# Moving seven in-place multiplies by the output-norm gain from VectorE to GpSimd in a two-layer gated cross-attention kernel

**Profile.** The page is one execution under the profiler, slowest core; times in us unless marked ns, Lnnn a source line. Parts: engine busy times, 40 slices in busy tenths (PEclk is TensorE's granted clock), DMA queues, the critical chain, the costliest instruction groups (busy, mean ns, idle before and its releaser), DMA issues. The chain is left out here.

```text
span 1278.6 us, 30823 instructions
## 1 busy us (share of the span) xinstructions
PE 1179.6 (92%) x11604; PEld 844.3 (66%) x11660; DVE 1094.9 (86%) x1717; ACT 1001.6 (78%) x1727; POOL 821.7 (64%) x1306
## 2 busy tenths in 40 slices
PE   4699999999999999999998999999889999488898
PEld 3367777777777777777774566666767777254387
DVE  3488989899999998898888899998657999879977
ACT  1288888888878787788876999999555777789895
POOL 3148687786877768777778788875305877687100
PEclk9799999999999999999999999999999999599999
DMA  9677877787878787767722000000455474064099
GB/s 154 115 152 138 177 157 156 161 141 167 162 126 190 146 166 145 128 124 126 126 68 69 1 2 1 2 1 19 146 170 142 109 192 116 0 263 199 1 361 363
DMA packets 127972, 165.71 MB, mean 130 GB/s; under 512 B 47554, under 2 KB 80450, under 8 KB 124354
## 3 DMA queue, kind: packets, MB, share of 16 engines
q1 hardware_dynamic: 127056, 162.95, 54.4%
q10 hardware_dynamic: 768, 0.79, 0.5%
HBM read 78.69 MB, written 33.03 MB: 87 GB/s over the span
## 5 line engine op out<-in xcount | busy, mean ns | idle before, releaser
L745 ACT ACTIVATE exp_t<-psum 128x512 f32<-128x512 f32 x512 | 278.6, 599 | 98.5 <-PE psum L617 98.5
L817 DVE TENSOR_REDUCE neg_max<-psum 128x8 f32<-128x1024 f32 x256 | 312.4, 1220 | 33.1 <-PE psum L599 26.2
L937 POOL TENSOR_TENSOR rs<-rs,minus_half 128x16 f32<-128x16 f32 x64 | 187.1, 2924 | 5.0
L617 PEld LDWEIGHTS psum<-q_stack,k_stack 50*128 50x128 f32 x2048 | 133.4, 186 | 74.5 <-ACT exp_t L745 39.4
L617 PE MATMUL psum<-q_stack,k_stack 50*128 50x128 f32 x2048 | 169.7, 285 | 0.5 <-ACT exp_t L745 0.5
L599 PE MATMUL psum<-k_stack,q_stack 48*128 48x256 f32 x1024 | 119.7, 311 | 19.9 <-DVE neg_max L817 16.7
L632 PE MATMUL psum<-exp_t,v_pad 128*32 128x256 f32 x2048 | 137.0, 385 | 0.4 <-DVE x_state L848 0.4
L1090 PE MATMUL psum<-f_w,f_xqt 128*128 128x512 bf16 x481 | 115.2, 379 | 3.6 <-DVE f_hid L1251 1.4
L929 POOL TENSOR_TENSOR sq<-u 128x256 f32<-128x256 f32 x64 | 39.3, 615 | 115.2 <-DVE u L838 115.2
L107 DVE BATCH_NORM_STATS2 norm_stats<-x_state 128x6 f32<-128x256 f32 x256 | 102.1, 412 | 12.1 <-DMA x_state<-in_x 11.5
L734 ACT ACTIVATE q_stack<-psum 128x512 fp32r<-128x512 f32 x128 | 75.7, 591 | 30.2 <-PE psum L587 30.2
(11 more groups left out here) (256 smaller groups left out, 2931.4 us busy)
## 6 DMA issues: line engine op xcount, KB each, us to landing
k_stack<-k_hi SPq DMA_DIRECT2D x252, 128.0 KB, 4.4
k_stack<-k_lo SPq DMA_DIRECT2D x126, 128.0 KB, 4.5
g_scratch<-f_gelu SPq DMA_DIRECT2D x14, 1024.0 KB, 4.3
f_gelu<-g_scratch SPq DMA_DIRECT2D x9, 1024.0 KB, 12.7
ctx_t<-in_ctx_t SPq DMA_DIRECT2D x32, 256.0 KB, 5.1
x_state<-in_x SPq DMA_DIRECT2D x16, 512.0 KB, 6.5
v_in<-in_ctx SPq DMA_DIRECT2D x32, 256.0 KB, 4.4
v_scratch<-v_in SPq DMA_DIRECT2D x32, 256.0 KB, 4.7
```

What stands on the lines that cost most here:

```text
L617: r = e.matmul(psum[:, bank + j, o:o + P], self.k_st[rows, b // 2 % self.NK, pair // 2 % 2, pair % 2, i, pair // 4, b % 2, :], self.q_st[r ...
L745: e.activation(self.prob[:, n % 3, j].rearrange("p n w t -> p (n w t)"), psum[:, self.score_bank(n) + j, :], ACT.Exp).then_inc(s["exp"], 1)
L817: e.tensor_reduce(self.negm[:, b % 2, :, :, 2 * u:2 * u + 2].rearrange("p j w n -> p j n w"), psum[:, 0:2, :].rearrange("p j (n w k) -> p ...
L937: e.tensor_tensor(self.rs[:, i], self.rs[:, i], self.expo[:, :], ALU.pow).then_inc(s["pool"], 1)
```

**Starting point.**

| | before |
|---|---|
| median of 3 runs | 1280.29 us (1280.22 to 1280.43) |
| profiled execution, its own time | 1280.43 us |
| its span in the trace | 1278.6 us |
| PE (TensorE) busy | 1179.6 us, 92% |
| DVE (VectorE) busy | 1094.9 us, 86% |
| ACT (ScalarE) busy | 1001.6 us, 78% |
| POOL (GpSimd) busy | 821.7 us, 64% |

**Computes.**

```python
# L1_xattn: q = layernorm(x), k = v = ctx, 4 heads of 64
...
C = qk * D
normalizer = jnp.maximum(jnp.abs(jnp.sum(C, axis=-1, keepdims=True)), jnp.exp(-max_log_D))
h = jnp.einsum('bhst,bhtd->bhsd', C / (normalizer + EPS), vh)
mean = jnp.mean(h, axis=-1, keepdims=True)
var = jnp.mean((h - mean) ** 2, axis=-1, keepdims=True)
h_norm = (h - mean) * jax.lax.rsqrt(var + 1e-05)
h_norm = h_norm * outnorm_scale.reshape(1, NH, 1, DH)
...
x = x + jnp.tanh(g_ffn[0]) * _L0_ffn_ref(_layernorm(x, axis=-1), ...)
x = x + jnp.tanh(g_xattn[1]) * _L1_xattn_ref(_layernorm(x, axis=-1), ctx_1024, ctx_1024, ...)
x = x + jnp.tanh(g_ffn[1]) * _L1_ffn_ref(_layernorm(x, axis=-1), ...)
```

**Modification.**

`scaled` is taken over by GpSimd for the seven couples 6, 8, 14, 18, 22, 26 and 28 that VectorE had; only couple 30 stays on VectorE. In VectorE's program the place of `scaled(30)` moves from behind `sum_squares` to directly behind `scale` (in that step `sum_squares` has nothing left to do). GpSimd runs `scaled` at the beginning of its step, before `factor` and `next_moments`.

```diff
     NUM_RING = 6
-    DVE_SCALES = (6,8,14,18,22,26,28,30)
-    NEXT_RING, CENTRED = 4, NP - 2
+    POOL_SCALES, NEXT_RING, CENTRED = 30, 4, NP - 2
 
@@ VectorE, loop over i
             if i % 2 == 1 and 0 <= i - 5 < self.NP:
                 scale(i - 5, 2)
+                if i - 5 >= self.POOL_SCALES:
+                    scaled(i - 5)
             if i % 2 == 1 and 0 <= i - 3 < self.NP:
                 sum_squares(i - 3, 2)
-            if i % 2 == 1 and i - 5 in self.DVE_SCALES:
-                scaled(i - 5)
             if i % 2 == 0 and 0 <= i - 6 < self.NP:
                 add(i - 6, 2)
@@ GpSimd, loop over i
-            if i % 2 == 1 and 0 <= i - 5 < self.NP and i - 5 not in self.DVE_SCALES:
+            if i % 2 == 1 and 0 <= i - 5 < self.POOL_SCALES:
                 scaled(i - 5)
             if i % 2 == 1 and 0 <= (i - 3) // 2 < self.NP // 2:
                 factor((i - 3) // 2)
```

**Effect.** The kernel now needs 0.61% more time.

| | before | after |
|---|---|---|
| median of 8 runs | 1280.26 us (1278.23 to 1280.86) | 1288.49 us (1283.51 to 1289.98) |
| ratio to before, 95% interval | | 1.0061 (1.0046 to 1.0077) |
| VectorE busy over the span | 1094.9 us | 1089.0 us |
| GpSimd busy over the span | 821.7 us | 837.2 us |

A forecast was written before the change was run, and what follows sets the result against it. The prediction took VectorE to bound the loop; losses of 1.3 + 1.1 + 1.1 + 1.3 = 4.8 us, taken as 4.2 us with off-path rounding, gave 1284.5 us, in a range of 1279.0 to 1289.0 us.

The forecast's parts named there:

- VectorE bounds the loop and 7.9 us leave it: Loop, about 1000 to 1090 us: VectorE busy 9.96 of 10.00 us; seven multiplies of about 1.13 us leave it, 7.9 us.
- Couple 8 is 1.3 us late behind the splitting of the gates: Add of couple 8: GpSimd splits gates until about 1010.1, its multiply ends near 1012.5, the add comes 1.3 us late.
- Couple 10 costs about 1.1 us more: Couple 10 and its add: the power (2.91 us) and moments (3.7 us) behind couple 8's multiply are delayed, about 1.1 us more.
- Couples 14, 18 and 22 lose 1.1 us together: Right behind the moments: each add waits about 1.5 us against 1.13 saved, 0.4 lost each, 1.1 us together.
- The tail costs 1.3 us: End of the block: couple 26 delays the factor of couple 28 by about 1.3 us on the ending chain.
- The sum of the steps: Whole loop: 1.3 + 1.1 + 1.1 + 1.3 = 4.8 us slower, taken as 4.2 us with off-path rounding included.
- The other side: Loop: GpSimd's moments stay at 3.7 us, adds wait 0.5 us, half of 7.9 us kept, 1276.5 us; faster by over 0.2%: 0.17.

**Why the prediction had the direction right and half the size.**

The prediction was 1284.5 us, 4.2 us slower; the measured time is 1288.49 us, 8.2 slower by the medians. The main cause is GpSimd's chain: it had no room where the moved multiplies stand. VectorE was rid of seven multiplies of 1.13 us each, 7.9 us. It waited 10.1 to 11.8 us in its adds for GpSimd's multiply and 1.8 to 1.9 us in its `scale` for GpSimd's factor, which it had not done before. Two things show that it is GpSimd's room, and not the multiply as such. With the power of the factor (2.91 us on GpSimd) replaced by a short multiplication (the factor is then no inverse root), the same change made the kernel 8.7 us faster, 1270.92 against 1279.66 us. And with couple 8 alone left on VectorE, the loss went from 0.61% to 0.16% (0.02 to 0.30%), and the loop's from 7.0 or 8.2 us to 4.0.

The changed kernel was traced twice, in executions of 1283.37 and 1288.52 us. The loop is measured from the `scale` of couple 6 (pairs 6 and 7; a couple is named by its first pair) to the last maximum: the first execution took 8.2 us longer there than before and the second 7.0. Step by step, by the second trace, in which VectorE waited for TensorE no longer than before (4.1 us):

- "VectorE bounds the loop and 7.9 us leave it." Right in the main: it was busy 9.96 of 10 us. With the power taken out, 6.0 us of the 7.9 appeared in the loop. At couple 6 only 0.5 of the 1.1 us saved came through: GpSimd's multiply ran beside a VectorE operation that read two tensors in SBUF, and this took 0.94 us instead of 0.27.
- "Couple 8 is 1.3 us late behind the splitting of the gates." Missed: its add waited 1.4 us, but came 0.1 us earlier than before, counted from couple 6. GpSimd finished the splitting some 1.5 us sooner, for the most part because one of its small operations was no longer held up behind VectorE's multiply (0.43 instead of 1.45 us).
- "Couple 10 costs about 1.1 us more." Mis-sized: its add waited 2.7 us and lost 2.9. GpSimd's multiply for it came 2.9 us later than before: the power ahead of it began 0.8 us later and took 0.9 us longer, and the moments took 4.9 us instead of 3.8. The first of these was seen, the lengthening of the other two was not. VectorE's add begins the moment GpSimd's multiply ends, and so does GpSimd's next work. Behind each add that had waited the power took 3.84 or 3.85 us instead of 2.91. In the second trace it is seven of the last eleven powers; in the kernel before only one of them was lengthened, to 4.01 us.
- The two last steps together came out near the forecast by luck: 2.7 us were lost up to the add of couple 10, and 1.3 + 1.1 = 2.4 us had been forecast.
- "Couples 14, 18 and 22 lose 1.1 us together: 1.5 us of waiting each against 1.13 saved." Right: they waited 1.6, 1.6 and 1.0 us, and 1.0 us was lost from couple 12 to couple 22.
- "The tail costs 1.3 us." The step that failed most: from couple 22 to the last maximum 3.3 us were lost. Couple 26 waited 2.7 us in its add. TensorE's scores are done there, so VectorE has one operation less between `scale` and `add`, and it reached the add earlier while GpSimd still made the moments. Two factors came late by 0.9 us each, behind lengthened powers. At the very end the moments were ready 3.6 us behind the add of couple 30 instead of 3.0, and VectorE waited 2.0 us instead of 1.4 for the rows that ScalarE normalises with them.
- The sum of the steps was 4.8 us; the forecast took 0.6 us off it without a measured reason, and nothing in the traces gives one.
- TensorE was not in the sum. In the first trace it stood idle for 2.1 us behind the stall at couple 10, and then the granted clock fell to 0.77 and 0.71 of full speed in two windows of 10 us (some of the time at 1.2 instead of 2.4 GHz); a group of 16 matmuls of the weighted values took 3.73 us instead of 2.02, and VectorE waited 2.04 us for scores. Part of that replaced a wait for GpSimd: the loop lost 8.2 us here and 7.0 in the second trace, so the clock was worth some 1.2 us. It fell at this place in all three traces with the stall at couple 10, and in none of the five without it. That the stall causes the fall is the likely reading; no run here holds the stall and changes the clock alone. The scores behind the idle time and the two groups of 16 matmuls, in the first trace:

```profile
1024.83 1.54 PE L1648 MATMUL psum<-a_qt,a_kt 64*128 64x128 f32 x16 [2.13 <-DVE a_dec L1868]
1026.30 3.73 PE L1659 MATMUL psum<-a_v,a_dec 128*128 128x96 f32 x16
...
1038.70 2.02 PE L1659 MATMUL psum<-a_v,a_dec 128*128 128x96 f32 x16
```

The other side, that GpSimd would be held up less with fewer VectorE multiplies beside it, was true in part. It held ahead of couple 8, and the moments ahead of couples 14, 18, 22 and 26 took 4.7 to 4.8 us instead of 5.0 to 5.3. Those ahead of couple 10 were held up more, and so was the power behind every add that had waited.

The Trainium skill, SBUF — State Buffer, "SBUF: two separate sides" and "Who interferes with whom", says that a VectorE instruction with two SBUF inputs contends with a GpSimd instruction that reads SBUF, and that the one that starts second is blocked until the first is done. The trace agrees for a GpSimd power that starts within 0.2 us behind VectorE's add: 3.85 us against 2.91. By that page the add should also wait for a power that is already running; the traces don't show that, as the last section tells, and here the measurement decides.

What stays open: the spread of the changed kernel's runs (1283.51 to 1289.98 us) was not traced execution by execution, and where the first trace made up 5.2 us outside the loop is not shown to have to do with the change.

**What to carry to other kernels.**

A busy share of 64% on the receiving engine says nothing about its room at the place where the moved work stands: lay its instructions, in their order, against the moment at which the bounding engine wants each result, and move only what fits into a gap that is there. An engine that is waited for also starts its next work together with the one that waited, so count what the two do to each other when they set off at the same time. When a stall appears in a loop, look at the granted TensorE clock behind it before the stall is taken for the whole cost. And where one engine's work thins out at the end of a loop, the gap that the moved work has to fit into may be shorter than in the middle.

**What the runs showed of the hardware.**

The hold-up between VectorE and GpSimd goes by who starts first, and it does not last for the whole of every instruction. Three pairs of the first trace after:

```profile
1048.21 2.91 POOL L1986 TENSOR_TENSOR a_fac<-a_fac,a_expo 128x16 f32<-128x16 f32 x1
1048.28 1.23 DVE L1905 TENSOR_TENSOR x_state<-x_state,a_hn 128x1024 f32<-128x1024 f32 x1
...
1066.54 2.91 POOL L1986 TENSOR_TENSOR a_fac<-a_fac,a_expo 128x16 f32<-128x16 f32 x1
1066.95 1.20 DVE L1905 TENSOR_TENSOR x_state<-x_state,a_hn 128x1024 f32<-128x1024 f32 x1
...
1076.62 1.23 DVE L1905 TENSOR_TENSOR x_state<-x_state,a_hn 128x1024 f32<-128x1024 f32 x1 [1.02 <-POOL a_hn L1992]
1076.78 3.85 POOL L1986 TENSOR_TENSOR a_fac<-a_fac,a_expo 128x16 f32<-128x16 f32 x1
```

A power that started 0.07 or 0.41 us ahead of the add took its 2.91 us, and the add its usual 1.2; one that started 0.16 us behind it took 3.85. At almost the same start it is the power that loses, even if it is the first by the records; in the trace of before, by 0.02 us (with 0.06 us or more it took 2.91):

```profile
1019.60 4.01 POOL L1987 TENSOR_TENSOR a_fac<-a_fac,a_expo 128x16 f32<-128x16 f32 x1
1019.62 1.22 DVE L1906 TENSOR_TENSOR x_state<-x_state,a_hn 128x1024 f32<-128x1024 f32 x1
```

No add that started up to 2.2 us into a running power took longer for it (1.20 to 1.24 us). Small GpSimd operations of 0.2 us that begin during a VectorE multiply or add of two SBUF tensors last until it ends: 1.24 us at 1013.52 in the same trace. The GpSimd multiply of 128x1024 never took over 2.37 us, and here it was the other way round: a VectorE operation on two SBUF tensors that began during it took 0.94 us instead of 0.27. It ended at 997.83, just behind the multiply's end at 997.68 (start us, us, of the first trace after):

```profile
995.33 2.35 POOL L1992 TENSOR_TENSOR a_hn<-a_hn,a_onorm 128x1024 f32<-128x1024 f32 x1
...
996.89 0.94 DVE L1845 SCALAR_TENSOR_TENSOR a_scan<-a_gates,a_scan 128x128 f32<-128x128 f32 x1
```
